# A state-space block with a routed feed-forward layer: squares summed in TensorE, a new order of the steps, and a last group split over engines

## What was changed

It has three parts.

- The step `sum` is gone. `ms` now takes two accumulating matmuls for each tile, one for each half of the channels, where it took one of the added halves.
- `STEPS`, `LAST` and `PAIR` have another order. The order of the matmuls, of the vector work and of the transfers changes with them.
- The last of the 16 groups ends in another way. Tiles 2 and 3 of its second matmul go to another PSUM bank (`tail_bank`), the statistics are taken in two halves, the Newton steps are on DVE, tiles 0 and 1 are normalized on ACT and added to the residual on POOL tile by tile, tiles 2 and 3 are normalized and added on DVE, and the store goes out in two halves.

The lists `LAST` and `PAIR` are cut here to a few of their lines.

```diff
@@ -176,6 +176,11 @@
+        def second_tile(g, t):
+
+            bank = tail_bank if g == NM - 1 and t >= MT // 2 else second_in(g)
+            return bank[:, t * D:(t + 1) * D]
+
...
@@ -215,17 +221,16 @@
         STEPS = [
             ('job', 0),
             ('chunk', 0), ('conv', 0),
-            ('chunk', 1), ('conv', 1), ('state', 0), ('square', 1), ('exp', 4), ('conv', 2), ('sum', 1),
-            ('chunk', 2), ('outproj', 1), ('ms', 1), ('chain', 1), ('exp', 5), ('job', 1), ('conv', 3), ('exp', 6),
-            ('newton', 1), ('state', 1), ('conv', 4), ('exp', 7), ('apply', 1), ('conv', 5),
-            ('chunk', 3), ('state', 2), ('silu', 0), ('job', 4), ('back', 0), ('state', 3), ('gate', 0), ('job', 2),
-            ('chunk', 4), ('exp', 8), ('x1', 1), ('conv', 6), ('outproj', 0), ('square', 0), ('conv', 7),
-            ('chunk', 5), ('silu', 1), ('sum', 0), ('conv', 8), ('exp', 9), ('state', 4), ('ms', 0), ('chain', 0),
-            ('job', 3),
+            ('chunk', 1), ('conv', 1), ('state', 0), ('square', 1), ('exp', 4), ('conv', 2),
+            ('chunk', 2), ('outproj', 1), ('ms', 1), ('chain', 1), ('exp', 5), ('job', 1), ('exp', 6), ('conv', 3),
+            ('newton', 1), ('state', 1), ('conv', 4), ('exp', 7), ('conv', 5), ('apply', 1), ('state', 2),
+            ('chunk', 3), ('silu', 0), ('job', 4), ('state', 3), ('back', 0), ('gate', 0), ('job', 2),
+            ('chunk', 4), ('conv', 6), ('exp', 8), ('x1', 1), ('outproj', 0), ('square', 0), ('conv', 7),
+            ('chunk', 5), ('conv', 8), ('exp', 9), ('silu', 1), ('state', 4), ('ms', 0), ('chain', 0), ('job', 3),
             ('chunk', 6), ('conv', 9), ('exp', 10), ('conv', 10), ('logits', 0), ('conv', 11), ('newton', 0),
-            ('state', 5), ('silu', 2),
-            ('chunk', 7), ('apply', 0), ('job', 5), ('x1', 0), ('state', 6), ('silu', 3), ('back', 1), ('exp', 11),
-            ('state', 7), ('logits', 1), ('gate', 1),
+            ('silu', 2), ('state', 5), ('apply', 0),
+            ('chunk', 7), ('job', 5), ('state', 6), ('silu', 3), ('x1', 0), ('back', 1), ('exp', 11), ('state', 7),
+            ('logits', 1), ('gate', 1),
         ]
@@ LAST and PAIR @@
-            ('square', 1),
-            ('chunk', 0), ('route', 0), ('exp', 4), ('compare', 0, 0, 0), ('state', 0),
-            ('chunk', 1), ('exp', 5), ('exp', 6), ('keep', 0, 0, 0), ('outproj', 1),
-            ('chunk', 2), ('sum', 1), ('reduce', 0, 0, 0), ('exp', 7), ('ms', 1), ('chain', 1), ('weigh', 0, 0, 0),
-            ('newton', 1), ('first', 0, 0, 0), ('state', 1), ('turn', 0, 0, 0), ('gates_out', 0, 0, 0),
-            ('gates', 0, 0, 0),
-            ('chunk', 3), ('state', 2), ('apply', 1), ('shares', 0, 0, 0), ('first', 0, 0, 1), ('back', 0),
...
-            ('gates_out', 1, 0, 0), ('tail', 8), ('second', 0, 1, 1), ('tail', 9), ('second', 0, 1, 2),
-            ('compare', 2, 0, 0), ('tail', 10), ('tail', 11), ('tail', 12), ('first', 1, 0, 0), ('tail', 13),
-            ('compare', 3, 0, 0), ('keep', 2, 0, 0), ('route', 1),
+            ('chunk', 0), ('route', 0), ('compare', 0, 0, 0), ('keep', 0, 0, 0), ('exp', 4),
+            ('chunk', 1), ('reduce', 0, 0, 0), ('square', 1), ('outproj', 1), ('exp', 5), ('exp', 6), ('state', 0),
+           
+            ('chunk', 2), ('exp', 7), ('ms', 1), ('chain', 1), ('first', 0, 0, 0), ('state', 1), ('newton', 1),
+            ('weigh', 0, 0, 0), ('turn', 0, 0, 0), ('apply', 1),
+            ('chunk', 3), ('gates_out', 0, 0, 0), ('gates', 0, 0, 0), ('state', 2), ('first', 0, 0, 1), ('state', 3),
+            ('back', 0), ('x1', 1),
+            ('chunk', 4), ('compare', 1, 0, 0), ('gate', 0), ('first', 0, 0, 2), ('square', 0), ('logits', 0),
...
+            ('second', 0, 1, 0), ('second', 0, 1, 1), ('tail', 9), ('second', 0, 1, 2), ('tail', 10), ('tail', 11),
+            ('compare', 2, 0, 0), ('tail', 12), ('keep', 2, 0, 0), ('reduce', 2, 0, 0), ('weigh', 2, 0, 0),
+            ('route', 1), ('output', 0, 0, 0), ('first', 1, 0, 1), ('second', 0, 1, 3),
-            ('stats', -1, 0), ('newton', -1, 0),
-            ('first', 0, 0, 0),
-            ('first', 0, 0, 1), ('second', -1, 1, 0), ('reduce', 1), ('store', -2, 1),
...
+            ('stats', -1, 0), ('reduce', 1),
+            ('first', 0, 0, 0), ('second', -1, 1, 0), ('newton', -1, 0), ('weigh', 1),
+            ('first', 0, 0, 1), ('store', -2, 1),
...
@@ -482,10 +489,16 @@
-                sp.wait_ge(S["ob_done"], g + 1)
-                sp.dma_start(out_v[:, g * MT:(g + 1) * MT, :], outb[q]).then_inc(stored[q], 16)
+                if g == NM - 1:
+                    for a, ready in ((1, "end_out"), (0, "ob_done")):
+                        sp.wait_ge(S[ready], 1 if a else g + 1)
+                        sp.dma_start(out_v[:, g * MT + a * MT // 2:g * MT + (a + 1) * MT // 2, :],
+                                     outb[q][:, a * MT // 2:(a + 1) * MT // 2, :]).then_inc(stored[q], 16)
+                else:
+                    sp.wait_ge(S["ob_done"], g + 1)
+                    sp.dma_start(out_v[:, g * MT:(g + 1) * MT, :], outb[q]).then_inc(stored[q], 16)
...
@@ -637,6 +650,15 @@
+            def apply_end(g, q):
+                act.wait_ge(S["end_newton"], SHIFTED)
+                act.wait_ge(S["ob_done"], g - 1)
+                for t in range(MT // 2):
+                    n = q * MT + t
+                    nc.scalar.activation(onf[q][:, t, :], second_tile(g, t), ACT.Identity,
+                                         scale=ln["rst"][:, n:n + 1], bias=ln["shift"][:, n:n + 1]).then_inc(S["onf_done"], 1)
...
@@ -749,10 +773,6 @@
-                    elif what == "sum":
-                        g = (s - k) * 2 + k
-                        pool.wait_ge(S["sq_done"], g + 1)
-                        nc.gpsimd.tensor_tensor(sq[:, 0, :], sq[:, 0, :], sq[:, 1, :], ALU.add).then_inc(S["sqs_done"], 1)
...
@@ -807,7 +827,14 @@
-                nc.gpsimd.tensor_tensor(outb[q], onf[q], x_all[:, g * MT:(g + 1) * MT, :], ALU.add).then_inc(S["ob_done"], 1)
+                if g == NM - 1:
+                    for t in range(MT // 2):
+                        pool.wait_ge(S["onf_done"], g + 1 + t)
+                        last = nc.gpsimd.tensor_tensor(outb[q][:, t, :], onf[q][:, t, :], x_all[:, g * MT + t, :], ALU.add)
+                    last.then_inc(S["ob_done"], 1)
+                else:
+                    nc.gpsimd.tensor_tensor(outb[q], onf[q], x_all[:, g * MT:(g + 1) * MT, :], ALU.add
+                                            ).then_inc(S["ob_done"], 1)
...
@@ -824,7 +851,7 @@
-                elif what == "newton":
+                elif what == "newton" and g_of(p, q) < NM - 1:
...
@@ -1074,12 +1101,84 @@
-                norm_coefs([lambda t=t: second_in(g)[:, t * D:(t + 1) * D] for t in range(MT)], "fout_chain", g * TAIL_CHAIN,
-                           q * MT, (q + 1) * MT, to={n: ln[n][:, q * MT:(q + 1) * MT] for n in ("y", "mhalf", "nmean")})
+                cols = slice(q * MT, (q + 1) * MT)
+                to = {n: ln[n][:, cols] for n in ("y", "mhalf", "nmean")}
+                norm_coefs([lambda t=t: second_tile(g, t) for t in range(MT)], "fout_chain", g * TAIL_CHAIN,
+                           q * MT, (q + 1) * MT, to=to)
+            def end_norm(g, q):
+                at = 0
+                def link(ins):
+                    nonlocal at
+                    at = at + 1
+                    ins.then_inc(S["end_chain"], 1)
+                    dve.wait_ge(S["end_chain"], at)
+                cols = slice(q * MT, (q + 1) * MT)
+                v, a = veps[:, cols], nt_a[:, cols]
+                dve.wait_ge(S["fout_newton"], (g - 1) * SHIFTED)
+                for part in range(2):
+                    tiles = range(part * MT // 2, (part + 1) * MT // 2)
+                    dve.wait_ge(S["half_out"], part + 1)
+                    for t in tiles:
+                        last = nc.vector.bn_stats(st6[:, q * MT + t, :], second_tile(g, t))
+                    link(last)
+                    for t in tiles:
+                        last = nc.vector.bn_aggr(mv[:, q * MT + t, :], st6[:, q * MT + t, :])
+                    link(last)
+                nc.vector.tensor_scalar(ln["nmean"][:, cols], mv[:, cols, 0], -1.0, None, ALU.mult)
+                link(nc.vector.tensor_scalar(v, mv[:, cols, 1], EPS, None, ALU.add))
+                link(nc.vector.tensor_scalar(a.bitcast(i32), v.bitcast(i32), 1, None, ALU.logical_shift_right))
+                link(nc.vector.tensor_scalar(ln["y"][:, cols].bitcast(i32), a.bitcast(i32), -1.0, MAGIC, ALU.mult, ALU.add))
+                link(nc.vector.tensor_scalar(ln["mhalf"][:, cols], v, -0.5, None, ALU.mult))
+            def end_newton(q):
+                at = 0
+                def link(ins):
+                    nonlocal at
+                    at = at + 1
+                    ins.then_inc(S["end_newton"], 1)
+                    dve.wait_ge(S["end_newton"], at)
```

(101 more changed lines are left out.)

## The computation

```python
x = u
h = layernorm(x)
z, xBC, dt = split(h @ in_proj_w)                 # 256 + 512 + 4 columns
xBC = silu(causal_conv1d(xBC, conv_w, conv_b))    # 4 taps
y = ssd(x_heads, softplus(dt + dt_bias), -exp(A_log), B, C) + D_param * x_heads
g = y * silu(z)
g = g * rsqrt(mean(g * g, -1) + 1e-5) * norm_w    # 256 channels
x = x + layernorm(g @ out_proj_w)

h = layernorm(x)
scores = sigmoid(h @ gate_W) * route_scale        # 8 experts, the best 2 are kept
expert_out = sum_e gate[e] * (gelu(h @ W1[e] + b1[e]) @ W2[e] + b2[e])
shared = gelu(h @ Ws1 + bs1) @ Ws2 + bs2
return x + layernorm(expert_out + shared)
```

## Where the time went without the edit

| | before |
|---|---|
| median of 3 runs | 629.76 us (629.75 to 635.1) |
| profiled execution | 627.34 us, its span 625.4 us |
| mean granted TensorE clock | 0.946 |
| PE busy, share of the span | 521.3 us, 83% |
| DVE busy | 445.1 us, 71% |
| ACT busy | 385.9 us, 62% |
| POOL busy | 348.6 us, 56% |
| chain that ended last, by engine | PE 37%; DVE 22%; POOL 17%; issue 12%; ACT 10% |

### One profiled run, no edit

How to read it: one execution, slowest core, us unless ns; L and a number is a source line. 1 busy time by engine, 2 the same in 40 slices (tenths; PEclk the granted TensorE clock), 3 DMA queues, 4 the chain that set the end, 5 groups by cost and what they waited for, 6 DMA issues and landing times.

```text
span 625.4 us, 10820 instructions
## 1 busy us (share of the span) xinstructions
PE 521.3 (83%) x3390; PEld 354.5 (57%) x3390; DVE 445.1 (71%) x1295; ACT 385.9 (62%) x611; POOL 348.6 (56%) x811
## 2 busy tenths in 40 slices
PE   0877368888898898898898898878986899999991
PEld 0566124655665665665565565555755577777671
DVE  5682517877977977977977977976873777777651
ACT  0874545866966966966966967963233566555651
POOL 5852014556665765765756756746767155555444
PEclk9997669999999999999999999997996899999997
DMA  9400000000000000000000000002304457665531
GB/s 252 109 2 7 15 4 3 0 20 4 18 18 3 18 19 4 18 18 3 19 20 3 17 19 3 19 18 64 94 17 102 111 137 171 155 167 152 139 82 49
DMA packets 35955, 32.69 MB, mean 52 GB/s; under 512 B 7115, under 2 KB 25340, under 8 KB 35899
## 3 DMA queue, kind: packets, MB, share of 16 engines
q1 hardware_dynamic: 34651, 31.53, 20.1%
q10 hardware_dynamic: 1248, 0.48, 0.3%
HBM read 23.05 MB, written 4.65 MB: 44 GB/s over the span
## 4 chain that ended last, share of the span: by engine, by line
PE 37%; DVE 22%; POOL 17%; issue 12%; ACT 10%; DMA 2%; SPq 1%; POOLq 0%; ACTq 0%; DVEq 0%
DVE xbc L954 9%; PE proj L1259 8%; PE proj L1205 7%; PE ys_bank L1284 4%; PE sx_bank L1284 4%; PE ys_bank L1187 3%; DVE st L855 3%; POOL xn_tile L767 3%; POOL LE L741 3%; DVE LE L942 2%; ACT LE L556 2%; DVE Xdt L935 2%; ACT L556 1%; POOL Sd L713 1%; POOL pn_b L790 1%
## 5 line engine op out<-in xcount | busy, mean ns | idle before, releaser
L954 DVE SCALAR_TENSOR_TENSOR xbc<-proj,cw,xbc 128x1021 f32<-128x1021 f32 (+2 forms) x90 | 115.1, 1279 | 12.8 <-ACT xbc L567 11.5
L748 POOL TENSOR_TENSOR Xw<-Xdt,dec_all 128x256 f32<-128x256 f32 x56 | 34.4, 614 | 129.4 <-DVE Xdt L935 129.4
L1205 PE MATMUL proj<-xT_all,w_in 128*128 128x512 f32 x180 | 92.8, 640 | 15.9 <-DVE xbc L954 15.2
L556 ACT ACTIVATE LE<-exp_bank 128x1024 f32<-128x1024 f32 x64 | 65.5, 1024 | 22.2 <-PE exp_bank L1158 22.0
L1259 PE MATMUL proj<-xT_all,w 128*128 128x512 f32 x128 | 68.1, 634 | 4.3 <-ACT exp_bank L630 4.3
L741 POOL TENSOR_TENSOR LE<-LE,xbc 128x512 f32<-128x512 f32 x56 | 71.3, 1273 | 0.0
L630 ACT ACTIVATE exp_bank<-proj,b 128x512 f32<-128x512 f32 x64 | 41.8, 664 | 41.5 <-PE proj L1259 37.1
L567 ACT ACTIVATE xbc<-proj,cb,cw 128x1024 f32<-128x1024 f32 x30 | 36.2, 1205 | 38.4 <-PE proj L1205 38.4
L1205 PEld LDWEIGHTS proj<-xT_all,w_in 128*128 128x128 f32 x180 | 32.8, 199 | 45.9 <-issue 24.8
L1187 PE MATMUL ys_bank<-LE,Xdt 128*64 128x128 f32 x512 | 52.2, 288 | 1.0 <-POOL LE L741 0.7
L962 DVE TENSOR_TENSOR St<-ys_bank,Sd 128x256 f32<-128x256 f32 x48 | 20.2, 422 | 42.2 <-PE ys_bank L1187 35.1
(11 more groups left out here) (186 smaller groups left out, 1294.5 us busy)
## 6 DMA issues: line engine op xcount, KB each, us to landing
zs<-gates SPq DMA_DIRECT2D x16, 512.0 KB, 6.1
LE<-gates SPq DMA_DIRECT2D x16, 512.0 KB, 6.8
x_all<-in_u SPq DMA_DIRECT2D x16, 256.0 KB, 5.7
x_all<-on SPq DMA_DIRECT2D x16, 256.0 KB, 2.3
out_dram<-LE SPq DMA_DIRECT2D x16, 256.0 KB, 2.4
csl<-cs_rows SPq DMA_DIRECT2D x48, 4.0 KB
w<-in_W SPq DMA_DIRECT2D x2, 256.0 KB
w_in<-in_in_proj_w ACTq DMA_DIRECT2D x1, 386.0 KB, 4.4
```

What stands on the lines that cost most here:

```text
L556: nc.scalar.activation(LE[:, k % TPS, :, :], exp_bank[:, :, :], ACT.Exp).then_inc(S["exp_done"], 1)
L954: nc.vector.scalar_tensor_tensor(y, seq_cols[pair_of(s, JOBS.index(c))][:, 0:SEQ - late], cw[:, c, i:i + 1], y, ALU.mult, ALU.add).then_in ...
L1205: last = mm(seq_pair[pair_of(s, k)][:, m, :], w_in[:, col:col + P], xT_all[:, at:at + MW], start=True, stop=True)
```

## Measured

Change in run time: -1.0%.

The changed kernel takes 623.38 us in the median of 6 runs (622.72 to 625.78), the kernel before 629.75 us in the median of 6 runs beside it (628.45 to 635.1). The ratio is 0.9897, with a 95% interval from 0.9858 to 0.9936: faster by about 1%.

What follows compares the result with a forecast made beforehand. The prediction saw three stretches with different limits: a serial chain at the end, mostly POOL in the last scan, and a loop with some PE time free. It summed 629.76 - 3.5 - 1.5 - 2.5 = 622.3 us, range 614 to 631.

Steps and rivals of the forecast that it cites:

- The end: After the last statistics, one serial chain: Newton on DVE and a last group shared between engines save about 3.5 us.
- waiting behind POOL's addition: At the kernel's end: with Newton on DVE the last group no longer queues behind the previous group's addition, about -1.3 us.
- half of the statistics early: In the last group at the kernel's end: half of the statistics come early, -0.45 us.
- normalization and last addition together: In the last group: half of the tiles leave ACT, -0.7 to -0.9 us; the last addition is halved, -0.6 us.
- The last scan: POOL carries most of the chain and loses two additions of 1.28 us; PE pays more matmuls but often waits: -1.5 us.
- The loop: Repeated seven times: POOL's additions become PE matmuls, about 2 us a repetition; with the new order, -2.5 us in all.
- a small gain of 0.35 us a repetition: In the loop: the assumed gain from the new order, which the prediction said it couldn't read from rows.
- about 4 us of PE are free in a repetition: In the loop: PE, busy for 56.18 of 62 us, has about 4 us free in some 46 us.
- The strongest way to a slower end: Loop bound by PE's order, 2 us paid seven times, +14 us: 639 us; slower by over 1% had chance 0.11.

## Review

### Why the prediction was right in sum, and where its parts were wrong

The forecast was 622.3 us, faster; measured were 623.38 us. The sum came out, but only one of its three parts did, so the close sum is in good part luck. The stretches below are cut at the multiplications by the gate, one for each of the 16 groups of tiles, on DVE: the loop goes from the first gate to the 14th, the last scan and the feed-forward layer from there to PE's last matmul, and the end lies behind that. "The products" are the second set of matmuls that takes the place of POOL's addition.

- **The end, forecast at -3.5 us: right.** It went from 13.10 to 9.51 us, -3.59 us. With the split taken out of the changed kernel it was 13.18 us again. The terms: waiting behind POOL's addition -1.56 us (forecast -1.3: the statistics were done at 614.58 and Newton began at 616.17 us before; 616.06 and 616.09 us after), half of the statistics early -0.51 us (forecast -0.45), normalization and last addition together -0.98 us (forecast -1.3 to -1.5), and a shorter store, -0.52 us, which was not in the sum. The forecast terms add up to -3.05 to -3.25 us, not to the -3.5 us that was written; the store made up for that.
- **The last scan, forecast at -1.5 us, because POOL carries most of the chain there and its two additions leave it: the term was not far off, but it is the small part of what came.** POOL did carry the chain, with 27.9 of the 50.0 us from the 14th to the 16th gate. With the products alone, in the old order, the stretch from the 14th gate to PE's last matmul became 1.05 us shorter; in the new order they are worth 1.3 us there (with the additions left on POOL, one of them early, the stretch took 197.66 us instead of 196.35). But the changed kernel gained 5.83 us. With the lists `LAST` and `PAIR` put back in their old order 5.0 us were lost again. The cause is their new order: in the 59 to 62 us from the 15th gate on, PE is idle for 6.41 us instead of 10.67 us, and behind that it has next to no gaps. The prediction gave the order of these lists no term.
- **The loop, forecast at -2.5 us, with "a small gain of 0.35 us a repetition" for the new order: wrong in sign.** It became 4.35 us longer. The new order costs 0.44 to 0.52 us in each steady repetition: 46.83 us with the products and 46.87 us with the additions, against 46.34 to 46.39 us and 46.35 us in the old order. This was the step that rested on no row; the prediction said so and took a gain all the same. Another 1.57 us is lost once, at the loop's start, by the products. The two misses, +6.9 us in the loop and -4.3 us behind it, cancel in good part.
- **That about 4 us of PE are free in a repetition and take the products up: right.** With the products alone a repetition took 46.34 us, though PE had 43.07 us to do instead of 41.59 us. The strongest way to a slower end, 2 us paid seven times, did not come about.

**The main cause of the measured 1% is the order of work at the end of the kernel and the split of its last group, not the way the squares are added.** In us, each from a run that undoes it or does it alone: order of `LAST` and `PAIR` -5.0, split end -3.6, order of the loop +2.5 to +2.8 (+2.1 to +3.0 with the stretch behind it), products +0.5. They add up to about -5.5 us; measured behind the start were -5.07 us by the profiles, and -6.37 us by the medians, which hold the varying start too. With the additions left on POOL and one of them placed in a gap of POOL's queue, the kernel took 622.61 us; with the old order of the loop 620.97 us.

Open is which wait makes the new order of the loop longer. In a steady repetition PE waits for less than before (3.49 us without a matmul, 4.76 us before), and DVE, ACT and POOL have no more work; no run took a single step of the loop back. The chain that ended last says where to look. In a repetition of all five kernels with the new order it holds 22.6 us of DVE, 13.4 us of PE, 6.8 us of POOL and nothing of ACT, with the products as with the additions. With the products in the old order it holds 10.05 us of DVE, 23.7 to 23.9 us of PE and 8.8 us of ACT. So the new order put DVE's queue on the path.

### What to carry to other kernels

Moving an operation to another engine is worth what its place in that engine's queue costs, and often this can be had by moving it in the queue: here an addition of 1.27 us made a stretch 4.4 us longer in one place of the queue (31.20 against 26.80 us without it) and 0.4 us longer a little earlier (27.18 us), where its engine was waiting anyway. A change made of several parts is best judged by marks that occur in every version (here the gates), since a loss in one stretch hides behind a gain in another. Where one engine is gapless to the end, look ahead of that stretch for its gaps: 4.26 us less of PE's gaps went with 4.83 us less of time here.

### What the runs showed of the hardware

**DVE and POOL hindered each other in the new Newton steps.** One of the 13 small steps on DVE took 1.11 us, where its like take 0.16 us. In the timeline of DVE after:

```profile
616.89 0.16 DVE L1151 TENSOR_TENSOR nt_a<-nt_y 128x4 f32<-128x4 f32 x1
617.08 1.11 DVE L1152 TENSOR_TENSOR veps<-nt_a,ln_mhalf 128x4 f32<-128x4 f32 x1
618.23 0.17 DVE L1153 TENSOR_SCALAR nt_a<-veps 128x4 f32<-128x4 f32 x1
```

And POOL's addition for the group before, in its timeline:

```profile
616.91 1.27 POOL L836 TENSOR_TENSOR LE<-LE,x_all 128x512 f32<-128x512 f32 x1 [1.67 <-ACT LE L669]
```

The long step starts while POOL's addition runs and ends with it (618.19 and 618.18 us). The same step took 1.11 to 1.16 us in all five kernels with the split end, each time beside that addition. With 0.95 us less in this step Newton would have taken about 2.55 us on DVE, an estimate, instead of 3.5 us. The Trainium skill, page GPSIMD Engine Reference, section Specifications, says that GpSimd shares its SBUF interfaces with VectorE and contends with its instructions that have two inputs in SBUF. The trace agrees: the step that was held has two inputs in SBUF. The same trace has it the other way round at the 16th gate, where DVE began first (465.34 us, 1.22 us, two inputs in SBUF) and a Newton step of POOL, 0.20 us otherwise, lasted until DVE's end (466.62 and 466.56 us); in the timeline of POOL:

```profile
465.41 1.21 POOL L812 TENSOR_TENSOR pn_y<-pn_c,ln_y 128x4 f32<-128x4 f32 x1
```

And where one of DVE's two inputs lies in PSUM, nothing was held: of the 64 multiplications `LE<-LE,sx_bank`, 56 ran for over half of their time beside an instruction of POOL longer than 0.5 us, and took 0.68 us like the others. No run moved the addition away, so the sharing as the cause is supported by these pairs, but not shown by an experiment.

**One drop of the clock went with the products.** The first half repetition, from the first to the second gate, took 23.94 to 24.11 us in the five kernels with products and 21.72 to 22.45 us in the three with additions. Two runs in stretches of 4 us, first the kernel with the early addition, then the one with products in the old order of the loop (the granted clock is the third figure from the end):

```profile
124.00:128.00 4.00, 1.92 (x22) 1.51 (x23) 3.93 (x4) 3.96 (x4) 2.59 (x14) 1.00 0.00 0
128.00:132.00 4.00, 4.00 (x25) 1.93 (x24) 2.23 (x8) 3.98 (x9) 3.08 (x3) 1.00 0.00 0
```

```profile
124.00:128.00 4.00, 1.96 (x4) 0.91 (x5) 3.73 (x7) 2.81 (x7) 2.91 (x9) 0.87 0.02 4
128.00:132.00 4.00, 3.87 (x23) 1.93 (x21) 0.83 (x3) 2.97 (x3) 1.46 (x2) 0.71 0.17 66
```

PE was busy for about half of the time from 124 to 128 us in both, and the clock fell from 2.4 to 1.2 GHz for a while in one of them. All five kernels with products showed this fall, none of the three with additions did. Each has one profile; why the fall comes with the products wasn't tried.
